# Weight preparation in pairs of slices, on ScalarE alone

**Profiler page.** The page is one execution under the profiler, slowest core; times in us unless marked ns, Lnnn a source line. Parts: engine busy times, 40 slices in busy tenths (PEclk is TensorE's granted clock), DMA queues, the critical chain, the costliest instruction groups (busy, mean ns, idle before and its releaser), DMA issues.

```text
span 3414.1 us, 38960 instructions; the slowest of 8 cores (3382.8 to 3414.1 us)
## 1 busy us (share of the span) xinstructions
PE 2277.8 (67%) x14790; PEld 1179.8 (35%) x14790; DVE 850.5 (25%) x1636; ACT 1037.6 (30%) x1418; POOL 57.1 (2%) x108
## 2 busy tenths in 40 slices
PE   1377878777666765578777777626742764878877
PEld 0133333333223321346465566402332321333333
DVE  1532223233322225443322211240110000022022
ACT  2122222222211114446444444313222214222222
POOL 0000000000000000000000000000011000000000
PEclk9599999999888887565655655658865885888988
DMA  4111111111111101010100100143234010210010
GB/s 126 31 56 44 49 44 44 50 50 44 42 17 19 16 7 25 26 57 2 56 2 1 57 2 2 62 136 56 31 53 66 0 25 0 50 50 22 28 50 25
DMA packets 58441, 129.66 MB, mean 38 GB/s; under 512 B 7561, under 2 KB 15755, under 8 KB 55700
## 3 DMA queue, kind: packets, MB, share of 16 engines
q1 hardware_dynamic: 39700, 92.56, 8.2%
q0 software_dynamic: 18560, 34.61, 6.7%
HBM read 142.88 MB, written 18.88 MB: 47 GB/s over the span
## 4 chain that ended last, share of the span: by engine, by line
PE 50%; ACT 18%; DMA 13%; DVE 11%; issue 7%; ACTq 0%; DVEq 0%; SPq 0%; POOL 0%; POOLq 0%; PEldq 0%
PE PS L940 8%; PE PS L774 6%; ACT EB L962 6%; PE PS L1240 5%; PE PS L646 5%; PE PS L655 5%; DMA ILAND<-wd 5%; PE PS L1383 4%; PE PS L1452 4%; DMA ILAND<-wu 2%; DMA PLAND<-Wsel 2%; PE PS L1323 2%; ACT PRJ L782 2%; DVE PS L945 2%; PE PS L689 2%
## 5 line engine op out<-in xcount | busy, mean ns | idle before, releaser
L940 PE MATMUL PS<-Q,K 64*128 64x128 bf16 x2176 | 274.1, 304 | 123.5 <-ACT EB L962 118.5
L1240 PE MATMUL PS<-XN,W1FULL 128*128 128x512 bf16 x768 | 194.7, 418 | 151.3 <-DMA W1FULL<-Wk 78.7
L962 ACT ACTIVATE EB<-PS,negBh 128x1152 bf16<-128x1152 f32 (+7 forms) x128 | 204.0, 1594 | 256.1 <-DVE PS L945 242.9
L940 PEld LDWEIGHTS PS<-Q,K 64*128 64x128 bf16 x2176 | 211.6, 135 | 152.8 <-issue 142.1
L689 PE MATMUL PS<-HT,WDT 128*128 128x512 bf16 x768 | 222.9, 431 | 28.4 <-DVE HT L672 21.9
L774 PE MATMUL PS<-XN,WBLK 128*128 128x512 bf16 x768 | 211.2, 443 | 10.1 <-DVE K L789 5.1
L700 DVE TENSOR_TENSOR ACC<-ACC,PS 128x512 f32<-128x512 f32 x224 | 151.3, 688 | 194.2 <-PE PS L689 192.1
L945 DVE TENSOR_TENSOR PS<-PS,trinegT 128x128 f32<-128x128 f32 x256 | 76.7, 300 | 438.5 <-PE PS L940 428.9
L646 PE MATMUL PS<-XN,WGT 128*128 128x512 bf16 x768 | 172.4, 383 | 7.3 <-DVE ACC L700 5.7
L1240 PEld LDWEIGHTS PS<-XN,W1FULL 128*128 128x128 bf16 x768 | 79.8, 106 | 263.2 <-issue 192.7
L655 PE MATMUL PS<-XN,WUT 128*128 128x512 bf16 x768 | 169.7, 379 | 0.0
(11 more groups left out here) (163 smaller groups left out, 2631.2 us busy)
## 6 DMA issues: line engine op xcount, KB each, us to landing
PLAND<-Wsel POOLq DMA_DIRECT2D x64, 256.0 KB, 4.1
ILAND<-wd SPq DMA_DIRECT2D x64, 192.0 KB, 2.4
ILAND<-wu SPq DMA_DIRECT2D x23, 512.0 KB, 3.6
ILAND<-wg SPq DMA_DIRECT2D x21, 512.0 KB, 3.7
XF<-xT SPq DMA_DIRECT2D x1, 8192.0 KB, 36.3
XT<-xT SPq DMA_DIRECT2D x4, 2048.0 KB, 8.1
x1park<-XT SPq DMA_DIRECT2D x32, 256.0 KB
X1CH<-x1park SPq DMA_DIRECT2D x8, 1024.0 KB, 8.2
```

The lines of the kernel that those rows point to most:

```text
L940: tS = P.op("tensor", lambda t, h=h, gi=gi, tt=tt, off=off: t.matmul(PS[:, off + tt * 128:off + (tt + 1) * 128], head_k(h, ts(tt, 128)), h ...
L962: s.activation(EB2[:, slot, 0:klen], PS[:, 0:klen], AF.Exp, bias=negBh[:, h:h + 1]), inc=True)
L1240: P.op("tensor", lambda t, fc=fc, j=j, n=n: t.matmul(BK(n), W1FULL[:, j, ts(fc, 128)], src_xn[:, j, ts(n, 512)], start=(j == 0), stop=(j = ...
```

**Starting point.**

| what | value |
|---|---|
| time, median of 2 runs | 3488.06 us (3474.46 to 3501.67) |
| profiled execution, own time | 3415.73 us |
| its span, slowest core | 3414.1 us (3382.8 to 3414.1 over the cores) |
| TensorE matmul busy | 2277.8 us, 67% |
| ScalarE busy | 1037.6 us, 30% |
| VectorE busy | 850.5 us, 25% |
| granted TensorE clock, mean of the cores | 0.759 to 0.765 of full speed |
| share of the chain that ended last: transfers ILAND<-wd, ILAND<-wu | 5%, 2% |

**Computes.**

```python
xn = _layernorm(x, axis=-1)
wg, wu, wd = dequant(w_gate), dequant(w_up), dequant(w_down)  # int32 * 1/127
gate = einsum('bsd,hd->bsh', xn, wg)     # hidden = 3072
up   = einsum('bsd,hd->bsh', xn, wu)
h    = silu(gate) * up
ffn  = einsum('bsh,dh->bsd', h, wd)
g    = silu(ffn)
...
x = x + s * g                            # s: attention of the same layer
```

**Change tried.**

`prep_gen` works off two slices in a step, 7 steps in place of 14, still one step for every two units. A step converts both slices on ScalarE (in one instruction over 2048 columns when both are of wg or wu), then issues both transfers of the next pair, and then transposes the slices. A slice of wg or wu goes into two banks (4 and 5, or 6 and 7) and leaves them in one copy of 1024 columns. All conversions and copies are on ScalarE, in stage 0 too.

```diff
-    def prep_gen(g, pre_toks, dma_toks):
+    def prep_gen(g, pre_toks, pre_dma):
...
-        for i, (kind, w_i, idx, dma_fn) in enumerate(sl):
-            li = i % 4
-            il = i % 2
...
-                if g == 0:
-                    eng_c = "vector" if cflip[0] == 0 else "scalar"
-                    cflip[0] ^= 1
...
+        for p in range(nsl // 2):
+            i0 = 2 * p
...
+            if g == 0 and p < 2:
+                toks_bf = [pre_toks[i0], pre_toks[i0 + 1]]
             else:
...
+                P.wait("scalar", ("dw2", P.sems["dw2"][1]))
+                P.wait("scalar", land_guard2[i0 % 4])
+                P.wait("scalar", land_guard2[(i0 + 1) % 4])
+                if lns[0] == lns[1] == D and (i0 % 4) in (0, 2):
+                    tok_cv = P.op("scalar", lambda s, li=i0 % 4:
+                                  s.copy((LAND if li < 2 else LANDB)[:, :, :]
+                                         .rearrange("p a b -> p (a b)"),
+                                         ILAND[:, :, :].rearrange(
+                                             "p a b -> p (a b)")), inc=True)
                 else:
...
+                    for k in range(2):
+                        tok_cv = P.op("scalar", lambda s, li=(i0 + k) % 4,
+                                      il=k, ln=lns[k]: s.copy(
+                            LANDX(li)[:, 0:ln], ILAND[:, il, 0:ln]),
+                            inc=(k == 1))
+                ilg[0] = ilg[1] = tok_cv
+                toks_bf = [tok_cv, tok_cv]
+                if 2 * (p + 1) < nsl:
+                    P.wait("sync", tok_cv)
+                    sl[2 * p + 2][3](0)
+                    sl[2 * p + 3][3](1)
+            for k in range(2):
+                i = i0 + k
...
+                b0k = 4 + 2 * (i % 2)
+                P.wait("tensor", toks_bf[k])
...
+                P.wait("tensor", bev45_67[i % 2])
+                if kind == "gu":
...
+                    for u in range(8):
+                        bk = b0k + u // 4
+                        tkT = P.op("tensor", lambda t, li=li, u=u, bk=bk:
+                                   t.matmul(
+                            BK(bk, (u % 4) * 128, (u % 4 + 1) * 128),
+                            LANDX(li)[:, ts(u, 128)], ident[:, :],
+                            start=True, stop=True), inc=(u == 7))
+                    land_guard2[li] = tkT
+                    P.wait("scalar", tkT)
+                    tok = P.op("scalar", lambda s, dstbuf=dstbuf, hl=idx,
+                               b0k=b0k: s.copy(
+                        dstbuf[:, hl, :], PS[:, b0k * 512:(b0k + 2) * 512]),
+                        inc=True)
...
-            if tok_cv is not None and i + 2 < nsl:
-                P.wait("sync", ilg[(i + 2) % 2])
-                dma_toks[i + 2] = sl[i + 2][3]((i + 2) % 2)
             yield
```

More of the change, by code:

```diff
@@ L507, in build @@
     cflip = [0]
+    bev45_67 = {0: None, 1: None}
     def prep_issue2(g):
@@ L512, in prep_issue2 @@
         P.wait("sync", ilg[1])
-        t0 = sl[0][3](0)
+        sl[0][3](0)
         t1 = sl[1][3](1)
         return {0: t1, 1: t1}
-    def prep_gen(g, pre_toks, dma_toks):
+    def prep_gen(g, pre_toks, pre_dma):
         WGTg, WUTg, WDTg = WB[(g + 1) % 2]
@@ L520, in prep_gen @@
         sl = p2_slices(g)
-        tparity = 0
+        nsl = len(sl)
         first = True
-        nsl = len(sl)
-        for i, (kind, w_i, idx, dma_fn) in enumerate(sl):
-            li = i % 4
-            il = i % 2
-            if g == 0 and i < 4:
-                tok_bf = pre_toks[i]
-                tok_cv = None
-            else:
-                ln = D if kind == "gu" else HG * 128
-                if g == 0:
-                    eng_c = "vector" if cflip[0] == 0 else "scalar"
-                    cflip[0] ^= 1
-                else:
[L536 to L542, removed]
-                else:
[L544 to L558, removed]
-                    tkT = None
[L560 to L565, removed]
-                    land_guard2[li] = tkT
[L567 to L610, removed]
@@ new lines, in prep_gen @@
+        for p in range(nsl // 2):
+            i0 = 2 * p
+            toks_bf = [None, None]
+            tok_cv = None
+            if g == 0 and p < 2:
+                toks_bf = [pre_toks[i0], pre_toks[i0 + 1]]
+            else:
+                lns = [D if sl[i0 + k][0] == "gu" else HG * 128
+                       for k in range(2)]
+                P.wait("scalar", ("dw2", P.sems["dw2"][1]))
[7 more added lines that the diff above has]
+                                             "p a b -> p (a b)")), inc=True)
+                else:
+                    for k in range(2):
[11 more added lines that the diff above has]
+                i = i0 + k
+                kind, w_i, idx, _ = sl[i]
+                li = i % 4
+                bp = (i // 1) % 2 if kind == "wd" else i % 2
+                b0k = 4 + 2 * (i % 2)
+                P.wait("tensor", toks_bf[k])
+                if first:
+                    P.wait("tensor", ht_cur[0])
+                    first = False
+                P.wait("tensor", bev45_67[i % 2])
+                if kind == "gu":
+                    dstbuf = WGTg if w_i == 0 else WUTg
+                    tkT = None
+                    for u in range(8):
[11 more added lines that the diff above has]
+                        inc=True)
+                    lasts = tok
+                    bev45_67[i % 2] = tok
+                else:
+                    bk = b0k
+                    tkT = None
+                    for hl in range(HG):
+                        tkT = P.op("tensor", lambda t, li=li, hl=hl, bk=bk:
+                                   t.matmul(
+                            BK(bk, hl * 128, (hl + 1) * 128),
+                            LANDX(li)[:, ts(hl, 128)], ident[:, :],
+                            start=True, stop=True), inc=(hl == HG - 1))
+                    land_guard2[li] = tkT
+                    P.wait("scalar", tkT)
+                    tok = P.op("scalar", lambda s, dc=idx, WDTg=WDTg, bk=bk:
@@ L611, in prep_gen @@
                                s.copy(WDTg[:, dc, 0:HG * 128],
-                                      BK(bk6, 0, HG * 128)), inc=True)
+                                      BK(bk, 0, HG * 128)), inc=True)
                     lasts = tok
-                bev67[bk6] = tok
-                tparity ^= 1
+                    bev45_67[i % 2] = tok
             prep_done[g] = (lastv, lasts)
-            if tok_cv is not None and i + 2 < nsl:
-                P.wait("sync", ilg[(i + 2) % 2])
-                dma_toks[i + 2] = sl[i + 2][3]((i + 2) % 2)
@@ L624, in build @@
     sl0 = p2_slices(0)
[L625 to L628, removed]
+    sl0[4][3](0)
+    sl0[5][3](1)
+    for _ in prep_gen(0, preland, None):
         pass
```

**Outcome.** The edit saved 2.0% of the run time.

| | before | after |
|---|---|---|
| median of all runs | 3466.67 us (10 runs) | 3345.56 us (11 runs) |
| profiled execution | 3415.73 us | 3345.56 us |
| ratio, with 95% interval | 1 | 0.9798 (0.9784 to 0.9812) |
| span of the cores, median (slowest) | 3397.5 (3414.1) us | 3335.6 (3344.0) us |

So the gain is read from the ratio: 3345.56 / 0.9798 puts the kernel before at 3414.5 us, and the change at 69 us. It is clear of noise, but its interval has 0.98 inside, so whether it is more or less than 2% stays undecided.

A forecast was written before the change was run, and what follows sets the result against it. It took a serial chain of transfer and conversion as the limit in the down phases. Savings of 40 us in the first preparation and 26 us in seven stages, 66 us together, led from 3488.06 to 3422 us, range 3375 to 3460.

The forecast's parts named there:

- the first preparation: Ahead of the loop: on ScalarE alone it runs beside the layernorm, ends near 108 us, and saves 40 us.
- A down phase: With two slices per round trip each phase ends near 48.5 us, 3.7 us saved, 26 us in seven stages.
- Far less than half of the waiting: In the down phases only 14 units are hidden behind pairs; 18 follow bare, 15.8 us, so most waiting stays.
- The chain: Down phases: TensorE waits for ScalarE's conversion, that for a transfer issued only after the previous conversion; a phase lasts 52.2 us.
- The pair's transfers: Down phases: 2.75 us for a wd pair and 5.3 us for a wu pair, before conversion and handing over.
- the way to 3523 us: Transfers not overlapping, phases about 58 us, plus a clock about 2% lower in later stages, 34 us; chance of slower 0.04.

**Why the prediction was right.**

The main cause of the gain is the first preparation, the one ahead of the loop. Before, TensorE stood 39.5 us because the copies that free its PSUM banks alternated with VectorE, whose queue already held the whole layernorm. With everything on ScalarE, and in pairs, the first up matmul came 41.2 us sooner (50.3 in place of 91.5 us after the second sums of the layernorm). With single slices and only the engine changed it came 33.8 us sooner and the kernel took 0.9888 of the time before; with pairs kept and both engines put back the wait was there again with 38.8 us, and the first up matmul came only 10.0 us sooner than before. The second cause is the pairing in the seven down phases: 24.7 us. Together 66 us on the median core. Pairing here is all of it together, the shared round trip and the joined conversions and copies; no run takes these apart.

- The prediction let the first preparation end near 108 us, the first round of gate matmuls near 120 in place of 160.7, and counted 40 us for it. Right: the last transposes started at 108.06, and the gate round gave way to the up matmuls at 121.4. It put all of it down to the engine; the engine alone gives 33.8 us, and the other 7.4 need the pairs as well, with which the preparation ends some 10 us sooner than with single slices.
- A down phase was to end near 48.5 us after its start, 3.7 us saved, 26 us in seven. Right: the saving was 24.7 / 7 = 3.5 us, and the conversions of pairs 1, 2 and 6, expected about 8, 15 and 31.5 us into the phase, ended at 7.2, 14.7 and 31.5 us. What follows the last pair was put a little short: 17 us (15.8 of them for 18 units), and 18.2 us found, as the last transposes go first and the units behind them start at a slow pace (9 matmuls in 3.24 us, then 6 in 1.55).
- Far less than half of the waiting was to be won, since 14 units are hidden behind the pairs and 18 follow bare. Right, and shown: with a pair after every four units in place of two the last pair ended as late as ever, 32.5 us into the phase, but the phase took 37.1 us and the kernel 3268.6 us.
- The chain was called serial because a transfer is issued only after the previous conversion. True of the trace, but it is not the whole cause. In the kernel before, each conversion waited for the count of all transfers issued so far on one semaphore, and that includes the transfer into the other half, issued a moment earlier. With a semaphore for each half, and single slices, a phase took 34.0 us in place of 52.0 (medians over the phases of all cores) and the kernel 3276.0 us, less than the 3345.56 us of the changed kernel. Pairing pays the wait once for two slices; it does not take it away, since both halves are filled together and the next pair is issued only after the conversion. The Trainium skill, "DMA: Bandwidth & Descriptors", section "Why a DMA increments its semaphore by 16 and not by 1", asks for separate semaphores on grounds of correctness: "One semaphore per in-flight slot, not one per stream." The runs here show a price in time for one per stream: 742.2 against 616.5 us over the stretch with the seven phases.
- The pair's transfers were estimated at 2.75 us for two wd slices and 5.3 us for two wu slices. The chain shows 0.33 us of issuing the second and then 2.53 and 5.08 us, where a single slice took 2.38 and 3.55. So they overlap, and the granted clock behind the feed-forward part did not fall (0.71 before and after on the slowest cores): the way to 3523 us that the prediction named did not come about. The Trainium skill, the same page, section "Anatomy of one DMA — SWDGE (gpsimd) path", gives about 2.0 us fixed and bytes / 436e9 s for transfers that GpSimd issues; an estimate worked out from it is 2.45 us for a wd slice of 192 KB and 3.2 us for a wu slice of 512 KB. The transfers here are issued by SyncE, which this fit was not made for; the 2.38 us of wd are near it, the 3.55 us of wu above.
- The absolute time, 3422 us, is 66 us less than 3488.06 us, a median of two executions that lies above the 3414.5 us which the ratio implies. From 3414.5 us the same 66 us give 3348 us, against 3345.56 measured. So the measured time lies below the range of 3375 to 3460 us as it is written, by the start value and not by the gain: as shares of 3488.06 us the forecast is 0.981 and the range 0.968 to 0.992, and 0.9798 was measured.
- Not foreseen: the slowest core gained 69 to 70 us and the median core 62. The cores' ends lay 31 us apart before and 21 after in the profiled executions. The 4 us longer stretch behind the feed-forward part lies within what other kernels with the same code there showed (2492.6 to 2500.4 us). Neither was traced to a cause.

**What to carry to other kernels.**

Before an engine gets a share of a copy, look at what its queue holds at that moment: an engine that is 25% busy on average can be blocked for 40 us, and whoever waits for its copy stands with it. A double buffer on one semaphore was no double buffer here, since the consumer waited for the newest count; a semaphore for each half brought five times as much over the seven phases (125.7 against 24.7 us) as loading both halves together. And when a chain of round trips runs beside other work, count how much of that work is placed between its links: with four units in place of two between two pairs the same chain ended as late, and a phase was 11.3 us shorter.

**What the runs showed of the hardware.**

Behind a long stop TensorE ran at half its clock. Timeline of the kernel after, window 340 to 402:

```profile
364.84 1.87 PE L571 MATMUL PS<-ident,LAND 128*128 128x128 bf16 x16 [5.14 <-ACT LAND L538]
...
366.50 2.77 PE L668 MATMUL PS<-HT,WDT 128*128 128x512 bf16 x6
...
373.17 1.46 PE L668 MATMUL PS<-HT,WDT 128*128 128x512 bf16 x6
```

After a stop of 5.14 us the granted clock was 0.50 of full speed, the level of 1.2 GHz, for the 16 transposes and the six down matmuls behind them, which took 2.77 us; later in the phase six take 1.46 us, at a granted clock of 1.00, the level of 2.4 GHz. Over the seven down phases of all cores the median granted clock of a phase was 0.88 before and 0.86 after, 0.95 with a pair after every four units and 1.00 with a semaphore for each half, and the same matmuls kept TensorE busy for 32.2, 32.5, 28.8 and 27.3 us. So pairing removed waiting and gave back nothing of the clock, while the two experiments that removed most of the stops also won 3 to 5 us a phase of TensorE's own time; neither expectation had counted on it. Single phases differ (29.8 to 35.6 us before, 29.0 to 35.6 after). No run changed the stops alone, so that the stops set the clock is read from these rows and not tested by itself.
